# Turning the heads by four transpositions in a ring entry of their own

## The diff under test

Heads and maxima no longer share one ring entry. The heads get an entry at step 3 (`K_HEADS`), the maxima keep theirs at step 4. The heads of a unit are turned by four transpositions of 128x128 in place of four float32 products with a picked identity of 36 columns, so that ScalarE's copy picks 9 of every 32 columns from PSUM.

```diff
-        K_TURN, K_ACT, K_DVE = 4, 7, 2
+        K_HEADS, K_TURN, K_ACT, K_DVE = 3, 4, 7, 2
...
-                if j == 1 and kt == K_TURN:
+                if j == 1 and kt == K_HEADS and turns_heads(u):
+                    score_ring.append(("heads", u))
+                if j == 1 and kt == K_TURN and turns_maxima(u):
                     score_ring.append(("turn", u))
...
             def take_turned(u, src):
...
+                act.wait_ge(maxima_turned, u + 2)
+                if u >= 1:
+                    act.wait_ge(shift_loaded, 16 * SHIFTS * u)
+                nc.scalar.activation(shift[:, (u + 1) % 2, :], src[0:32, 0:128],
+                                     ACT.Identity).then_inc(maxima_taken, 1)
+
+            def take_heads(u, src):
+                if u >= 3:
+                    act.wait_ge(heads_taken, u - 2)
+                act.wait_ge(heads_turned, u)
+                nc.scalar.activation(heads_sb[:, (u - 1) % 2, :, :, :].rearrange("p t j c -> p (t j) c"),
+                                     src.rearrange("p (n c) -> p n c", c=32)[:, :, 0:HD + 1],
+                                     ACT.Identity).then_inc(heads_copied, 1)
...
-                    for t in range(ST):
-                        last = nc.tensor.matmul(dst[:, t * J * (HD + 1):(t + 1) * J * (HD + 1)],
-                                                pv_sb[:, (u - 1) % 2, t * 128:(t + 1) * 128],
-                                                ident[:, :].rearrange("p (j c) -> p j c", j=J)[:, :, 0:HD + 1],
-                                                start=True, stop=True)
...
+            def turn_heads(u, dst):
+
+                pe.wait_ge(pv_evac, u)
+                for t in range(ST):
+                    last = nc.tensor.transpose(dst[:, t * 128:(t + 1) * 128],
+                                               pv_sb[:, (u - 1) % 2, t * 128:(t + 1) * 128], ident[:, :])
+                last.then_inc(heads_turned, 1)
...
                     scores(s, 1)
-                    if kt == K_TURN:
+                    if kt == K_HEADS and turns_heads(u):
+                        score_bank_free("heads", u)
+                        turn_heads(u, score_bank("heads", u))
+                    if kt == K_TURN and turns_maxima(u):
                         score_bank_free("turn", u)
                         turn(u, score_bank("turn", u))
```

More of the change, by code:

```diff
@@ L53, in attention_mix_kernel @@
     KX = KR + 2
-    HEADS = ST * J * (HD + 1)
     Q_RUNS = [(0, 3, 0), (3, 2, 0), (5, 1, 0)]
@@ L636, in _ @@
                                          scale=SCALE).then_inc(exp_done, 1)
-                    if j == 1 and kt == K_TURN:
+                    if j == 1 and kt == K_HEADS and turns_heads(u):
+                        take_heads(u, score_bank("heads", u))
+                    if j == 1 and kt == K_TURN and turns_maxima(u):
                         take_turned(u, score_bank("turn", u))
@@ L651, in _ @@
             evacuate(NU - 1)
-            take_turned(NU, bank(2))
+            take_heads(NU, bank(2))
             o, hg = B - 1, HG - 1
@@ L757, in score_bank_free @@
                         taken(*placed(A_ROW, n))
-                    elif turns_heads(n):
+                    elif name == "heads":
                         pe.wait_ge(heads_copied, n)
@@ L815, in turn @@
             def turn(u, dst):
-                if turns_heads(u):
-                    pe.wait_ge(pv_evac, u)
-                    for t in range(ST):
-                        last = nc.tensor.matmul(dst[:, t * J * (HD + 1):(t + 1) * J * (HD + 1)],
-                                                pv_sb[:, (u - 1) % 2, t * 128:(t + 1) * 128],
-                                                ident[:, :].rearrange("p (j c) -> p j c", j=J)[:, :, 0:HD + 1],
-                                                start=True, stop=True)
[L824 to L829, removed]
+                pe.wait_ge(maxima_split, u + 2)
+                nc.tensor.transpose(dst[0:32, 0:128], max_parts[:, (u + 1) % 2, :, :].rearrange("p c n -> p (c n)"),
+                                    ident[:, :]).then_inc(maxima_turned, 1)
+            def turn_heads(u, dst):
[4 more added lines that the diff above has]
+                last.then_inc(heads_turned, 1)
             pe.wait_ge(w_first, 32)
@@ L888, in _ @@
             pe.wait_ge(exp_done, LAST * J)
-            turn(NU, bank(2))
+            turn_heads(NU, bank(2))
             for h in range(2):
```

## What the kernel has to compute

```python
xn = _layernorm(x)
# heads of the second attention: q, k, v of (B, 16, 1024, 8), made per sequence from xn
attn = softmax(einsum('bhsd,bhtd->bhst', q, k), axis=-1)
ctx = einsum('bhst,bhtd->bhsd', attn, v)
out = svd_moe(ctx, ...)            # output projection
x = x + attention_with_memory(xn, ...) + out
```

## The kernel as it stood

| | us |
|---|---|
| median of 3 runs | 1478.67 (1470.85 to 1479.54) |
| profiled execution, its own time | 1469.93 |
| its span | 1468.1 |
| TensorE matmuls busy | 1370.2 (93%) |
| VectorE busy | 1287.4 (88%) |
| ScalarE busy | 1183.5 (81%) |
| GpSimd busy | 248.2 (17%) |
| L820, products that turn the heads, 128x36 f32, 512 of them | 69.2 |
| L635, exponentials 128x512, 2048 of them | 1073.3 (602 ns each) |
| idle of TensorE before L798, L783 | 25.6, 39.5 |

### One profiled run, no edit

One profiled execution on the slowest core, in us unless ns is written; L12 is line 12 of the kernel. 1 busy time (PEld: TensorE's weight loads), 2 busy tenths in 40 slices (PEclk: granted clock), 3 DMA queues, 4 the chain that ended last, 5 costly groups with the idle time before them and its releaser, 6 DMA issues.

```text
span 1468.1 us, 25083 instructions
## 1 busy us (share of the span) xinstructions
PE 1370.2 (93%) x9216; PEld 369.9 (25%) x9216; DVE 1287.4 (88%) x1334; ACT 1183.5 (81%) x2347; POOL 248.2 (17%) x428
## 2 busy tenths in 40 slices
PE   2589999999999999999999999999999999999997
PEld 1222222222222222222222222222222222222222
DVE  5889999888999889988989989988898989999970
ACT  3068888888888789888888878888888878888886
POOL 3150021204201002301321102110430100000001
PEclk8589999999999999999999999999999999999999
DMA  5331222322222233122232213232222222232100
GB/s 153 66 88 41 47 57 53 76 55 51 70 55 54 39 66 75 53 48 52 58 76 56 49 43 76 45 66 55 69 60 47 55 50 53 55 55 50 28 2 15
DMA packets 61854, 83.07 MB, mean 57 GB/s; under 512 B 15012, under 2 KB 32932, under 8 KB 61732
## 3 DMA queue, kind: packets, MB, share of 16 engines
q1 hardware_dynamic: 56256, 67.68, 23.2%
q0 software_dynamic: 3792, 12.59, 3.0%
q10 hardware_dynamic: 1684, 1.20, 0.3%
HBM read 66.21 MB, written 14.68 MB: 55 GB/s over the span
## 4 chain that ended last, share of the span: by engine, by line
PE 71%; DVE 10%; ACT 10%; issue 5%; POOL 2%; DMA 1%; ACTq 1%; SPq 0%; POOLq 0%; DVEq 0%
PE psum L811 31%; PE psum L798 21%; PE psum L783 10%; ACT p_exp L635 8%; DVE neg_max L1079 8%; PE psum L820 4%; PE psum L695 2%; ACT pv_sb L607 1%; PE psum L700 1%; PE psum L725 1%; PE psum L745 1%; DMA max_k<-k_parts 1%; PE psum L827 0%; ACTq L534 0%; DMA bias<-in_b_qkv 0%
## 5 line engine op out<-in xcount | busy, mean ns | idle before, releaser
L1079 DVE TENSOR_REDUCE neg_max<-psum 128x1 f32<-128x1024 f32 x1024 | 1212.7, 1218 | 110.7 <-PE psum L783 97.2
L635 ACT ACTIVATE p_exp<-psum 128x512 f32<-128x512 f32 x2048 | 1073.3, 602 | 189.1 <-PE psum L798 182.6
L798 PE MATMUL psum<-exp_q,exp_k 50*128 50x512 bf16 x2048 | 637.0, 382 | 25.6 <-ACT p_exp L635 8.8
L811 PE MATMUL psum<-p_exp,v_now 128*32 128x512 f32 x4096 | 546.5, 606 | 0.1
L783 PE MATMUL psum<-max_k,max_q 48*128 48x512 bf16 x2048 | 480.3, 389 | 39.5 <-DVE neg_max L1079 22.3
L798 PEld LDWEIGHTS psum<-exp_q,exp_k 50*128 50x128 bf16 x2048 | 145.6, 94 | 626.6 <-ACT p_exp L635 516.1
L783 PEld LDWEIGHTS psum<-max_k,max_q 48*128 48x128 bf16 x2048 | 104.6, 94 | 222.9 <-DVE neg_max L1079 157.6
L811 PEld LDWEIGHTS psum<-p_exp,v_now 128*32 128x32 f32 x4096 | 80.9, 108 | 140.3 <-issue 131.9
L491 POOL TENSOR_TENSOR ctx_all<-heads_sb,sum_inv 128x128 f32<-128x128 f32 x64 | 26.0, 406 | 487.8 <-DVE sum_inv L1086 487.8
L480 POOL CAST top<-neg_max 128x16 bf16<-128x16 f32 x64 | 12.6, 197 | 529.9 <-DVE neg_max L1079 529.9
L820 PE MATMUL psum<-ident,pv_sb 128*128 128x36 f32 x512 | 69.2, 282 | 0.8 <-ACT pv_sb L607 0.8
(11 more groups left out here) (103 smaller groups left out, 415.6 us busy)
## 6 DMA issues: line engine op xcount, KB each, us to landing
max_q<-q_parts SPq DMA_DIRECT2D x64, 192.0 KB
max_q<-q_parts SPq DMA_DIRECT2D x64, 128.0 KB
exp_q<-shift SPq DMA_DIRECT2D x512, 1.0 KB
max_k<-k_parts SPq DMA_DIRECT2D x64, 96.0 KB
exp_q<-q_parts SPq DMA_DIRECT2D x64, 96.0 KB
exp_k<-k_parts SPq DMA_DIRECT2D x64, 96.0 KB
max_q<-q_parts SPq DMA_DIRECT2D x64, 64.0 KB
max_k<-k_parts SPq DMA_DIRECT2D x64, 64.0 KB
```

Of the source, the lines that this page charges most:

```text
L635: nc.scalar.activation(p_exp[:, s % 2, j, :], score_bank("score", J * s + j), ACT.Exp, scale=SCALE).then_inc(exp_done, 1)
L798: nc.tensor.matmul(score_bank("score", n), exp_k[at:at + KX, g % 2, p, kt * 128:(kt + 1) * 128], exp_q[at:at + KX, g % 2, p, half * HQ:(ha ...
L811: last = nc.tensor.matmul(pv_bank[32 * j:32 * j + 32, :], v_now[:, (u // 2) % 2, t, j, :], p_exp[:, q % 2, j, :], start=(t == 0), stop=(t ...
L1079: nc.vector.tensor_reduce(neg_max[:, mu % 2, col:col + 1], max_slot("max", n), AX.X, ALU.max, negate=True).then_inc(ring_free, 1)
```

## Measured

Change in run time: +0.68%.

| us | before | after |
|---|---|---|
| median of 20 runs each | 1470.42 (1468.67 to 1479.54) | 1482.56 (1480.47 to 1485.54) |
| ratio | | 1.0068, 95% interval 1.0055 to 1.0082 |
| span of the profiled execution | 1468.1 | 1480.8 |

The kernel became 0.68% slower, about 10 us by the ratio; the medians lie 12.1 us apart and the two spans 12.7 us. Six of the 20 runs of before took 1478 to 1480 us and the other 14 took 1469 to 1472 us, and the ratio averages over both, while the spans compare like runs. The 20 runs of before, taken beside those of after, replace its first three. The granted clock was 0.98 in both profiled executions.

The account below looks back on a forecast made before the run. The prediction took TensorE's sequence, with matmuls on it for 93% of the span, as the bound. A loss of 0.24 us per unit, 15 us over 63 units, taken as 10 after absorption, gave 1489 us, range 1472 to 1501.

Parts of the forecast that it names:

- A step with an extra entry: Steps 3 and 4 of a unit after the change: each was taken to last at least 2.94 us, however short its entry.
- The reason: Entry between score 1 and score 2 of a step: the last score waits for the second exponential, not the first.
- one step with four transpositions: Step already holding four 128x128 transpositions in the ring: 2.94 us, though they span 0.66; last two scores spread over 0.66.
- The sum: Steps 3 and 4 together: 5.88 us against 5.64, so 0.24 us lost per unit, 15 us over 63 units.
- the absorption: Where VectorE, 88% busy, lags, a longer step lets it catch up; the 15 us loss was taken as 10.
- The total: Whole kernel: 10 us slower, 1489 us; chances within 1% 0.52, slower by over 1% 0.36.
- The rival: Steps 3 and 4 limited by TensorE alone: 27 us gained, about 1452 us; chance of over 1% faster 0.12.

## Looking back

### Why the prediction was right

**The main cause.** The extra ring entry costs more than the cheaper turning gives. With heads in an entry of their own, step 3 of a unit grows from 2.515 to 2.971 us in the mean, since its last score has to wait for the second exponential of the step in place of the first; step 4, relieved of the heads, falls only from 3.185 to 2.932, since its own entry (the maxima's single transposition) holds it at the same 2.94 us. 0.20 us more a unit are 13 us in 64 units, against 12.7 between the spans; the ratio of the runs was 1.0068. With the heads' own entry but the eight products back in it the kernel took 1494.39 us against 1470.99 for the kernel before, so the entry alone costs 23 us, and the transpositions (1482.56 us) give 12 of them back.

**A step with an extra entry can't be shorter than 2.94 us, however short the entry: held.** Steps 3 and 4 both took 2.94 us in the trace after, with four transpositions and with one. With only one of the four transpositions left in the heads' entry, three quarters of the heads unturned, the time was 1481.10 us. The last score begins 0.06 us after the second exponential ends in both steps.

**The reason, that the last score waits for the second exponential: held, and isolated.** With the first two exponentials of step 3 shortened to half their columns (half of those weights left out) the step fell to 2.66 us and the kernel to 1467.24 us. With the last two shortened in their place the kernel took 1481.64 us and the step stayed at 2.94. For step 4 the wait is read from the trace; no run shortened its exponentials. A plain step of 2.45 us already waits for its first exponential, and the second ends 0.49 us later: 2.45 + 0.49 = 2.94. The prediction had read the 2.94 us from one step with four transpositions; that a shorter entry would meet the same floor was argued there, and the runs bore it out.

**The sum, two steps of 2.94 us against one of 2.45 and one of 3.19, 15 us, less 5 us for stalls that a longer step absorbs: the first part held, the absorption was half the size.** By means over all units the loss was 13 us. The plain step 3 of before was 2.515 us in the mean, not 2.45, since in 17 of 64 units it held a stall already (in one, of 2.63 us, TensorE stood idle for 0.49 us until VectorE was done with other work). With step 5, 0.013 us shorter after, the absorption was some 2 to 3 us, not 5.

**The total was nearer than its parts.** The forecast of 10 us was a little small against 12.1 between the medians and 12.7 between the spans. The ratio also gives 10 us, but step means and spans do not, so that agreement is luck. And 1489 us was counted from a median of three runs, 1478.67, where 20 runs gave 1470.42: 8 us too much in the base and 2 too little in the change make the 6 us between 1489 and the measured 1482.56.

**The rival, that TensorE's saving shows in full, 27 us: fell.** The saving exists: the heads' turning fell from 69.2 to 42.0 us of busy time, and its 0.42 us a unit was about right, as the maxima start 1.02 us after the first of eight products and 0.59 us after the first of four transpositions. But TensorE's total rose from 1370.2 to 1385.0 us, because scores that had run side by side were pulled apart. Without the extra entry the saving is real: with two of four tiles transposed in the shared entry the kernel took 1454.39 us, 1.1% less than before. The Trainium skill, "Perfetto Trace Analysis", section "Transposes", asks for logical transposes to be done by transpose and not by a matmul. That run agrees, with 0.64 us in place of 0.92 up to the maxima's transposition, and the change, at 1482.56 us, shows that where the turn is put can outweigh it.

**Two sizes of the runs that followed were off.** Eight products followed by the maxima's bfloat16 products take 1.02 us, not the 0.92 read up to a transposition behind them; with them back in the heads' own entry the kernel took 1494.39 us, 10 us more than expected, as step 3 was then TensorE's at 3.09 us. And four products behind two transpositions took 0.36 us, not half of 0.92, so the shared entry with two transpositions gained 17 us, not 10.

The Trainium skill, "Perfetto Trace Analysis", section "Matmuls", says that independent matmul groups should rotate through different PSUM banks so that emptying one overlaps the next group's matmuls. The trace agrees in part: the heads got an entry of their own in the rotation, but with three banks that entry makes the last score wait for an exponential that ends 0.49 us later (in step 4 its pair of scores is 0.88 us wide, and was 0.38 before).

### What to carry to other kernels

In a ring of few buffers count entries, not only work: a new entry shifts what each later one waits for, and a step may have a floor that no cheaper instruction in it can lower. Look for a step in the trace that already has such an entry; what it is longer than a plain step is the price of adding one, and in this kernel the price was the distance between two exponentials, 0.49 us. A pair of instructions spread apart with the same mean length shows the wait even where the engine hardly looks idle: TensorE's idle time before scores grew only from 25.6 to 31.9 us. A cheaper instruction is best tried inside the old entry first. Whether an entry at another place in the step, or a fourth bank, would cost less was not tried.

### What the runs showed of the hardware that was not expected

These distances are between the starts of single instructions in the traces, medians.

- Float32 instructions of TensorE that turn a tile follow each other at the same distance, whether 36 columns wide or 128: 0.112 us between the products, 0.109 us between the transpositions, from the second on. A product is two such instructions and a transposition one, so what the transpositions save lies in their number. From the last of a row of four or more to a bfloat16 product it is 0.21 us, which is why eight took 0.92 us up to a following float32 transposition and 1.02 up to a bfloat16 product.
- Only the first distance of a row differs: 0.13 us in the row of eight, 0.17 in a row of transpositions, and 0.03 for products behind two transpositions, so that four of these took 0.36 us. They also have another output, 9 columns in places of 16 that lie between those of the transposed tiles; which of the two makes the first distance short was not tried.
- A float32 transposition of 128x128 has a mean length of 287 ns in the profile, but one starts 0.11 us after another. The Trainium skill, "TensorE: Matmul & The Clock Gate", section "Part 4: PE-mode transpose", gives about 275 ns for a bfloat16 transpose in one kernel's context. The length measured here is near this, and the distance well under half of it.
- ScalarE's exponential of half the columns took 0.66 us for two against 1.09, a saving of 0.43 rather than the half of 1.09.
